# Softmax in rows: GpSimd divides the probabilities, TensorE turns them in blocks, expert weights come in quarters

### Which function is being tuned?

```python
def _L0_attn_ref(hidden_states, Wq, Wk, Wv, Wo):      # 8 x 512 x 512, 16 heads of 32
    q, k, v = (proj(Wq), proj(Wk), proj(Wv))
    q = q * cos + rotate_half(q) * sin
    k = k * cos + rotate_half(k) * sin
    scores = jnp.einsum('bhqd,bhkd->bhqk', q, k) / math.sqrt(HD)
    scores = jnp.where(causal, -jnp.inf, scores)
    attn = jax.nn.softmax(scores, axis=-1)
    out = jnp.einsum('bhqk,bhkd->bhqd', attn, v)
    out = out.transpose(0, 2, 1, 3).reshape(B, S, H)
    return jnp.einsum('bsh,oh->bso', out, Wo)

def _L0_ffn_ref(x, w_router, w_gate, w_up, w_down, w_sh_gate, w_sh_up, w_sh_down):   # 64 experts, top 4, capacity 64
    ...
    x_ec = xf[tok_ec]
    g = jax.nn.silu(jnp.einsum('ech,ehi->eci', x_ec, w_gate))
    u = jnp.einsum('ech,ehi->eci', x_ec, w_up)
    y = jnp.einsum('eci,eih->ech', g * u, w_down)
    contrib = (y * w_ec[..., None]).reshape(-1, h)
    combined = jnp.zeros_like(xf).at[tok_ec.reshape(-1)].add(contrib)
    ...

xn = _layernorm(x, axis=-1)
x = x + _L0_attn_ref(xn, ...) + _L0_ffn_ref(xn, ...)
```

### What does the change do?

- q and k are no longer split in three; a tile of 128 rows is projected, rotated and turned at once in fp32 (turn), and the four heads of a group lie in the 32-row quarters of the array.
- The scores are computed once, with queries in rows, in three fills of the four ring banks: row tile 3; row tiles 2 and 0; row tile 1. VectorE masks them and takes the extreme as the bias, ScalarE takes the exponentials with their row sums, VectorE inverts the sums, and GpSimd multiplies the probabilities in place by the inverse (divide).
- TensorE turns the ten blocks of 128 x 128 on and below the diagonal for all four heads, six are copied out by ScalarE and four by VectorE, and the values are multiplied with these, one group later. The second scores, the shifts, the matmul by ones and the affine_select are gone.
- The experts' gate and up weights are loaded, and multiplied, in four quarters along the contraction, each with its own semaphore, and block turns stand between the quarters.
- Of the value projections the second stands ahead of the groups, in banks outside the ring.

```diff
-        ring = [bank(f"ring{j}") for j in range(4)]
...
-        qk = sb("qk", [P, 2, NT, H])
+        x_rows = sb("x_rows", [P, NT, H])
...
-        parts = sb("parts", [P, 2, NT, GH, SPLIT], F32R)
...
+        turned = sb("turned", [P, 2, NG, S])
         prob = sb("prob", [P, GH, PW])
-        wo_out = sb("wo_out", [P, NT, H])
...
+        FILLS = ((3,), (2, 0), (1,))
+        POFF = (896, 1024, 512, 0)
+        SOFTMAX_N = NT * GH
+        BLOCKS = ((0, 3), (1, 3), (2, 3), (3, 3), (0, 2), (1, 2), (2, 2), (0, 0), (0, 1), (1, 1))
+        BY_DVE = ((2, 3), (3, 3), (1, 2), (0, 0))
+        BY_ACT = tuple(b for b in BLOCKS if b not in BY_DVE)
+        IN_EA = ((1, 3), (3, 3))
...
+        def fill_blocks(fill):
+            col = 0
+            for t in FILLS[fill]:
+                yield t, col, P * (t + 1)
...
             def gate_up(i, g):
-                sp.wait_ge(gu_full, START + PAIRS * i + g)
-                for ab in range(2):
+                n = PAIRS * i + g
+                for k in range(KC):
+                    if type(n) is not int or n:
+                        sp.wait_ge(gu_full, START + KC * (n - 1) + k + 1)
                     for w in range(2):
-                        sp.dma_start(wgu[:, w, ab], gv[w][bass.ds(i * 2 * PAIRS + (2 * g + ab), 1)]
-                                     .rearrange("e p k i -> p (e k) i")).then_inc(gu_in, 16)
+                        sp.dma_start(wgu[:, w, :, k], gv[w][bass.ds(2 * n, 2), :, k].rearrange("e p i -> p e i"))\
+                            .then_inc(gu_in[k], 16)
...
+                def divide(g, fill):
+                    pool.wait_ge(inv_ready, START + len(FILLS) * (NG * i + g) + fill + 1)
                     take_wait()
...
+                    for t in FILLS[fill]:
+                        part = prob[:, :, POFF[t]:POFF[t] + P * (t + 1)]
+                        last = nc.gpsimd.tensor_tensor(part, part, inv[:, t].unsqueeze(2).to_broadcast([P, GH, P * (t + 1)]),
+                                                       ALU.mult)
+                    last.then_inc(prob_ready, 1)
                 if is_first(i):
                     pool.wait_ge(table_ready, 1)
                     gather(0, 0)
                 scatter(0)
                 add_expert(0, 1)
                 for g in range(NG):
+                    divide(g, 0)
+                    if g:
+                        scatter(g)
                     if g + 2 < PAIRS or more:
                         gather(i, g + 2)
+                    divide(g, 1)
                     if g:
...
                         add_expert(g, 1)
-                    causal(g, 1)
-                add_expert(NG - 1, 1)
+                    divide(g, 2)
                 pool.wait_ge(wo_ready, START + NT * (i + 2))
...
+                def exps(g, fill, heads):
+                    for h in heads:
+                        act.wait_ge(s_read, START + len(FILLS) * GH * (NG * i + g) + GH * fill + h + 1)
+                        for t, col, width in fill_blocks(fill):
+                            nc.scalar.activation(prob[:, h, POFF[t]:POFF[t] + width], ring[:, h, col:col + width], ACT.Exp,
+                                                 scale=-1.0, bias=bias[:, t, h:h + 1],
+                                                 accum_out=total[:, t, h:h + 1]).then_inc(exp_done, 1)
+                def block_out(g, kt, qt):
+                    act.wait_ge(block_full, START + len(BLOCKS) * (NG * i + g) + BLOCKS.index((kt, qt)) + 1)
+                    nc.scalar.activation(block_of(probT, kt, qt), block_bank(kt, qt), ACT.Copy).then_inc(block_by_act, 1)
...
                     expert_rows(0, 0)
                     expert_tanh(0, 0)
                     expert_turned(0, 0)
+                act.wait_ge(added, FIRST + 16 * ADDS * i)
                 for g in range(NG):
                     next_pair = g + 1 < PAIRS or more
...
+                    if g:
+                        block_out(g - 1, 0, 1)
+                        exps(g, 0, range(1))
+                        expert_turned(i, g)
+                        exps(g, 0, range(1, 2))
+                        block_out(g - 1, 1, 1)
+                        exps(g, 0, range(2, GH))
+                    else:
+                        exps(g, 0, range(GH))
+                        value(2)
+                    exps(g, 1, range(2))
+                    if g == 0:
+                        value(3)
+                    block_out(g, 0, 3)
+                    exps(g, 1, range(2, 3))
+                    block_out(g, 1, 3)
+                    exps(g, 1, range(3, GH))
                     if next_pair:
                         expert_rows(i, g + 1)
...
+                    exps(g, 2, range(GH))
+                    block_out(g, 0, 2)
                     if g:
                         heads_out(g - 1)
...
+                def peaks(g, fill):
+                    dve.wait_ge(*full(i, "s", g, fill, GH - 1))
+                    n = len(FILLS) * g + fill
+                    nc.vector.memset(idle[:, n:n + 1], 0.0)
                     for h in range(GH):
...
+                        for t, col, width in fill_blocks(fill):
+                            part = ring[:, h, col:col + width]
                             last = nc.vector.tensor_tensor_reduce(
-                                out=part, in0=part, in1=mask[:, S - width:S], scale=1.0, scalar=-3e38,
-                                op0=ALU.add, op1=ALU.max, accum_out=peak[:, t, 2 * pair + hh:2 * pair + hh + 1])
+                                out=part, in0=part, in1=mask[:, S - width:S], scale=-SCALE, scalar=3e38,
+                                op0=ALU.add, op1=ALU.min, accum_out=bias[:, t, h:h + 1])
                         last.then_inc(s_read, 1)
...
+                def block_out(g, kt, qt):
+                    dve.wait_ge(block_full, START + len(BLOCKS) * (NG * i + g) + BLOCKS.index((kt, qt)) + 1)
+                    nc.vector.tensor_copy(block_of(probT, kt, qt), block_bank(kt, qt)).then_inc(block_by_dve, 1)
+                def inverse(g, fill):
+                    dve.wait_ge(exp_done, START + SOFTMAX_N * (NG * i + g) + exps_through(fill))
+                    first, last = min(FILLS[fill]), max(FILLS[fill])
+                    nc.vector.reciprocal(inv[:, first:last + 1:max(last - first, 1)],
+                                         total[:, first:last + 1:max(last - first, 1)]).then_inc(inv_ready, 1)
+                def heads_low(g):
                     dve.wait_ge(o_hi, START + NG * i + g + 1)
-                    nc.vector.tensor_tensor(xo[1][:, g], t2[:], xo[0][:, g].bitcast(F32), ALU.subtract)\
+                    nc.vector.tensor_tensor(xo[1][:, g], o_bank[:], xo[0][:, g].bitcast(F32), ALU.subtract)\
                         .then_inc(o_lo, 1)
...
+                    peaks(g, 0)
+                    inverse(g, 0)
+                    if g:
                         expert_out(g)
...
+                    peaks(g, 1)
+                    inverse(g, 1)
+                    block_out(g, 2, 3)
+                    block_out(g, 3, 3)
+                    peaks(g, 2)
+                    inverse(g, 2)
                     if g:
...
+                        heads_low(g - 1)
+                    block_out(g, 1, 2)
+                    block_out(g, 0, 0)
                     if g + 1 < PAIRS or more:
                         expert_gate(i, g + 1)
...
+                heads_low(NG - 1)
...
+            def expert_gate_up(i, g, chunks=range(KC)):
+                if chunks[0] == 0:
+                    pe.wait_ge(xeT_ready, START + PAIRS * i + g + 1)
+                    pe.wait_ge(ye_ready, START + PAIRS * i + g)
+                for k in chunks:
+                    pe.wait_ge(gu_in[k], START + 32 * (PAIRS * i + g + 1))
                     for w, b in ((0, ea), (1, eb)):
                         for ab in range(2):
                             last = nc.tensor.matmul(b[ab * CAP:(ab + 1) * CAP, 0:I],
                                                     xeT[:, k, ab * CAP:(ab + 1) * CAP], wgu[:, w, ab, k],
                                                     start=(k == 0), stop=(k == KC - 1), skip_group_check=True)
-                last.then_inc(gu_full, 1)
+                    last.then_inc(gu_full, 1)
...
+                def scores(g, fill):
+                    for s, value in quad_released(i, "s", g, fill):
+                        pe.wait_ge(s, value)
+                    banks = [bank_of("s", g, fill, h) for h in range(GH)]
+                    if g == 0 and fill == 0:
+                        pe.wait_ge(turn_ready, START + 2 * NT * (i + 1))
+                    for t, col, width in fill_blocks(fill):
+                        for h, b in enumerate(banks):
+                            d = slice(HD * h, HD * (h + 1))
+                            last = nc.tensor.matmul(b[:, col:col + width], turned[d, 0, g, t * P:(t + 1) * P],
```

(181 more changed lines are left out.)

302 lines of the change are left out of this document (58 added, 244 removed).

### What did one profiled run look like?

One profiled execution on the slowest core, in us unless ns is written; L12 is line 12 of the kernel. 1 busy time (PEld: TensorE's weight loads), 2 busy tenths in 40 slices (PEclk: granted clock), 3 DMA queues, 4 the chain that ended last, 5 costly groups with the idle time before them and its releaser, 6 DMA issues.

```text
span 1499.7 us, 26201 instructions
## 1 busy us (share of the span) xinstructions
PE 1415.6 (94%) x8808; PEld 976.9 (65%) x8808; DVE 1011.1 (67%) x2722; ACT 488.3 (33%) x905; POOL 514.7 (34%) x1000
## 2 busy tenths in 40 slices
PE   6999999698999999999999999999999999999995
PEld 5878888574557655766575657565756675567553
DVE  4888887564857685668566846674768476847682
ACT  2222212013531453144314431443154315331532
POOL 0365465512521252135213421342143214321421
PEclk9999999899999999999999999999999999999998
DMA  5242431517763375337534752475247514761532
GB/s 191 85 141 98 142 125 58 193 14 229 235 213 75 120 232 195 78 132 229 182 77 144 236 171 69 144 249 165 62 145 255 168 53 158 243 176 42 183 99 35
DMA packets 140092, 219.15 MB, mean 146 GB/s; under 512 B 19152, under 2 KB 86224, under 8 KB 139936
## 3 DMA queue, kind: packets, MB, share of 16 engines
q1 hardware_dynamic: 123824, 191.75, 37.0%
q0 software_dynamic: 16144, 25.74, 9.4%
HBM read 183.77 MB, written 33.98 MB: 145 GB/s over the span
## 4 chain that ended last, share of the span: by engine, by line
PE 55%; issue 17%; DVE 3%; ACT 2%; POOL 2%; DMA 1%; DVEq 0%; POOLq 0%; ACTq 0%
PE ring L1157 8%; PE ea L1134 6%; PE ring L57 6%; PE ring L1237 6%; PE ring L1172 5%; PE eb L1134 5%; PE sum_bank L1202 5%; PE ring L1186 5%; PE o_bank L1202 5%; PE eb L1222 5%; DVE stack_q L1104 2%; DMA out_rows<-ye,now_s 1%; ACT stack_q L972 1%; PE ea L1142 1%; ACT prob L945 1%
## 5 line engine op out<-in xcount | busy, mean ns | idle before, releaser
L810 POOL TENSOR_TENSOR pool_idle<-pool_zero 128x1 f32<-128x1 f32 x296 | 68.1, 230 | 794.0 <-PE ea L1124 351.8
L1035 DVE CUSTOM_DVE_ANT_0 ring<-ring,mask 128x512 f32<-128x512 f32 (+3 forms) x512 | 234.4, 519 | 55.3 <-issue 55.3
L945 ACT ACTIVATE prob<-ring 128x512 f32<-128x512 f32 x320 | 163.4, 614 | 0.1
L57 PE MATMUL ring<-w_h,xo_h 128*128 128x512 f32 x384 | 154.8, 403 | 2.8 <-DVE xo_l L1058 1.4
L57 PE MATMUL ring<-w_h,xo_l 128*128 128x512 f32 x384 | 151.7, 395 | 0.0
L57 PE MATMUL ring<-w_l,xo_h 128*128 128x512 f32 x384 | 151.4, 394 | 0.0
L77 POOL DMA_INDIRECT slots<-entry,row_u x128 | 135.1, 1055 | 37.3 <-issue 37.3
L1042 DVE RECIPROCAL t<-sum_bank 128x512 f32<-128x512 f32 x32 | 107.4, 3358 | 59.2 <-PE sum_bank L1202 58.4
L1186 PE MATMUL ring<-stack_q,stack_k 98*128 98x512 f32 (+3 forms) x512 | 118.3, 350 | 19.6 <-ACT stack_q L972 10.1
L1157 PE MATMUL ring<-ident,parts 128*96 128x128 f32 x1024 | 123.6, 274 | 8.8 <-POOL parts L857 7.1
L1186 PEld LDWEIGHTS ring<-stack_q,stack_k 98*128 98x128 f32 x512 | 82.1, 188 | 68.9 <-issue 23.5
(11 more groups left out here) (157 smaller groups left out, 2613.3 us busy)
## 6 DMA issues: line engine op xcount, KB each, us to landing
wgu<-in_w_gate SPq DMA_DIRECT2D x64, 768.0 KB, 6.6
wgu<-in_w_up SPq DMA_DIRECT2D x64, 768.0 KB, 8.7
wdn<-in_w_down SPq DMA_DIRECT2D x64, 768.0 KB, 6.1
x_in<-in_x SPq DMA_DIRECT2D x8, 1024.0 KB, 6.0
xn_rows<-xn SPq DMA_DIRECT2D x8, 1024.0 KB, 4.5
out_rows<-y_out SPq DMA_DIRECT2D x32, 256.0 KB, 2.0
qk<-xn_rows SPq DMA_DIRECT2D x8, 1024.0 KB, 12.2
out_rows<-wo_out POOLq DMA_DIRECT2D x8, 1024.0 KB, 9.7
```

The lines of the kernel that those rows point to most:

```text
L57: last = nc.tensor.matmul(out, left(a, c), right(b, c), start=(m == 0), stop=(m == len(terms) - 1))
L945: nc.scalar.activation(to, scores, ACT.Exp, scale=SCALE).then_inc(exp_done, 1)
L1035: last = nc.vector.tensor_tensor_reduce(out=part, in0=part, in1=mask[:, S - width:S], scale=1.0, scalar=-3e38, op0=ALU.add, op1=ALU.max, a ...
```

### How fast was the old version?

| what | value |
|---|---|
| time, median of 3 | 1506.64 us (1503.8 to 1506.95) |
| profiled execution: its own time, its span | 1501.36 us, 1499.7 us |
| TensorE matmul (PE), busy | 1415.6 us, 94% |
| VectorE (DVE), busy | 1011.1 us, 67% |
| ScalarE (ACT), busy | 488.3 us, 33% |
| GpSimd (POOL), busy | 514.7 us, 34% |
| DMA | 219.15 MB, mean 146 GB/s |
| exponential of 128x512 on ScalarE (line 945), 320 of them | mean 614 ns |
| granted TensorE clock, mean over the span | 0.992 |

### Faster or slower?

The edit cost 16.5% of the run time.

| | before | after |
|---|---|---|
| time, median | 1506.36 us (1503.8 to 1506.95) | 1751.97 us (1745.17 to 1765.74) |
| ratio | 1 | 1.1646, 95% interval 1.1569 to 1.1722 |
| span of the profiled execution | 1499.7 us | 1743.5 us |
| VectorE, ScalarE, GpSimd busy | 67%, 33%, 34% | 45%, 34%, 36% |
| mean granted TensorE clock | 0.992 | 0.912 |

A forecast was written before the change was run, and what follows sets the result against it. Each head group was taken as one serial chain of about 30 us; four groups take about 120 instead of 96 us, plus 2.8 ahead, minus about 1 at the tail: 25 us for each of eight sequences, predicting 1700 us, range 1600 to 1790.

The forecast's parts named there:

- Serial groups: Each head group becomes one serial chain across the engines: about 30 us against 24.86, and against 20.50 for the last.
- the second fill's sums: In a head group, the row sums of the second score fill were forecast ready at about 15.3 us.
- the wait and the gather: Before GpSimd's second division: two VectorE block copies, TensorE's turning of expert rows and GpSimd's gather take 4 us more.
- the division until the next block: GpSimd's second division in a head group, 2048 elements, was forecast at 4.3 us before the last blocks.
- the last four blocks with the weight quarters: At a group's end, TensorE's four blocks between four gate and up weight quarters take about 6 us.
- The division's price: GpSimd's second division of 2048 elements takes 4.3 us, from affine_select's 535 ns for 256.
- TensorE's saved work: In an inner head group TensorE's work falls from 24.37 to about 18 us, a gain expected not to be seen.
- Ahead of the groups: Before each sequence's head groups, a value projection of some 2.8 us moves in.
- The clock: A lower granted TensorE clock in the new gaps could add to the loss; no size was given.
- The strongest rival: In the groups, GpSimd multiplies twice as fast and copies hide: group 23 us, kernel 1485 us; faster had chance 0.10.
- the rival's other half: In the head groups, copies hide between the reductions; no separate size, part of the 23 us group and 1485 us kernel.

### Why was the prediction right, and where it was short?

The kernel took 1751.97 us where 1700 was predicted, with 1600 to 1790 as the range; it became 245 us slower, where 193 were forecast. **The main cause is the order of GpSimd's program: the gather of the next expert rows stands ahead of the second division and waits until TensorE has turned the rows gathered before, which it does only behind two block copies, and the blocks that TensorE needs next wait for that division. With the gather put behind the division, and all work kept, the kernel took 1629 us: 122 of the 245 us.**

- *Serial groups: right.* The prediction laid the group out as one chain of about 30 us: scores, reductions, exponentials, block copies, gather, division, blocks. The trace of the kernel after has 30.54 us for an inner group, at a granted clock of 0.89, against 24.86 before, and the gather's wait is there (GpSimd idle for 3.86 us while the inverse sums lay ready). In sum the groups grew by 192 us, as forecast, if the first expert pair's 12.4 us of matmuls, which moved out of the first group, are left aside. That the length hits so closely is in part luck, for the terms miss both ways: the second fill's sums were there 13.9 us into the group (15.3 forecast), the wait and the gather took 4.5 us (4 forecast), the division until the next block 3.9 (4.3 forecast), and the last four blocks with the weight quarters 8.25 (6 forecast), 1.6 of them by the clock.
- *The division's price: the size was right, its part was not.* 4.3 us were taken for 2048 elements, from a neighbouring operation's row; one row of 2048 took 3.60, and the second division, in two pieces, 3.74. But the division by itself isn't what costs. Cut to one column it gave 110 us as long as the gather stood ahead of it (1642 us), since the chain passed through it; with the gather and the first scaling moved, cutting it gave the kernel nothing (1588 against 1586 us).
- *TensorE's saved work: too hopeful.* The estimate was 18 us a group; in a group that ran at full clock, with the gather and the first scaling moved, it is busy for 20.85 of 25.08 us.
- *Ahead of the groups: the term that was missing.* The prediction had 2.8 us a sequence for a moved value projection, 22 in all; these stretches grew by 72.9 us, 12.4 of them by the first expert pair's matmuls, which only moved there. It didn't price that VectorE's scaling of the first expert pair had moved ahead of the rotations, where it waits for the store of the sequence before (6.82 us in the third sequence). With that alone put back the kernel took 1717 us, 35 less, and in the seven later sequences these stretches stood 3.2 us each above before: the 2.8 us for the value projection were about right.
- *The clock: named and left out of the sum.* The kernel before ran its groups at 1.00; the kernel after ran most of its groups at 0.84 to 0.94. With TensorE's waits filled by extra matmuls the clock of an inner group was 1.00, the group took 28.96 instead of 30.54 us, and the kernel 1694 us, 58 less. The page "TensorE: Matmul & The Clock Gate" of the Trainium skill (Part 1, "What's actually happening") says that the throttled state is the default and activity releases it; this pair of runs agrees.
- *The strongest rival* was a GpSimd twice as fast with all copies hidden, 1485 us. Even with nearly no division and with the gather and the scaling moved the kernel took 1588 us. The copies stayed in their places there, so the rival's other half was not tested.

With the gather behind the second division and the scaling behind the rotations the kernel took 1586 us, 80 above before. By the windows of its profiled execution (1591 us) the groups are 59 us above those of before and the stretches ahead of them 37, with 8 won at the end; 12 of the 37 are the first pair's matmuls again. An estimate of the clock's share: the 24 groups behind the first of each sequence take 635.8 us against 562.5, and the four of them that ran at 1.00 took 24.97 us in the mean. If all did, they would take 599 us, so about half of these 73 us goes with the clock. Most of the other half is the last group of a sequence, which took 20.9 us before and 24.9 at 1.00. No run here raised the clock of that kernel, so this share is read from its groups and not tested.

### What carries over to other kernels?

Taking work from the engine that bounds a stretch is worth only as much as the other engines' programs let through: follow one round of the loop through each engine's order, and look for an instruction with a distant dependence, such as a gather or a scaling that waits for a store, that stands ahead of one on the loop's path. Moving it adds no work and can be worth more than the arithmetic next to it: here the move gave 122 us, and removing nearly the whole division in place of it 110. A link on the chain of waits is worth only what it leads the next way by: with the gather and the scaling moved the first division lay on the chain with 3.56 us, and ScalarE, the first to want its result, had waited 0.43 us for it. And a TensorE that has been given waits may also lose its clock, so the price of a wait can be more than its length: here the blocks behind the second division took 8.25 us in place of the 6.67 that they took with the waits filled.

### What was not expected of the hardware?

- TensorE's last blocks and weight quarters of a group ran slower where they stood behind waits. In the kernel after the stretch from 760.40 to 763.60, behind a wait of 2.50 us at 757.95, has a mean granted clock of 0.61, and the next 2.6 us have 1.00 (the two levels are 1.2 and 2.4 GHz). With the waits filled by extra matmuls the same work ran at 1.00 throughout. Windows of the kernel after, in us; the last three numbers are the granted clock, the DMA share and GB/s:

```profile
760.40:763.60 3.20, 3.20 (x15) 1.45 (x13) 0.74 (x2) 0.00 (x0) 1.28 (x1) 0.61 0.75 194
763.60:766.20 2.60, 2.60 (x18) 1.30 (x17) 0.00 (x0) 1.07 (x2) 0.00 (x0) 1.00 0.69 210
```

- GpSimd multiplied 2048 fp32 elements a partition by a broadcast column in 3.62 us (mean of 32). The Trainium skill's "GPSIMD Engine Reference" (section 3.1) gives 4497 ns for a two-input add of that length, so here the measurement is a fifth lower; no run here multiplied two full inputs of that length.
- An exponential that also sums its row carries a second instruction on ScalarE, ACTIVATION_READ_ACCUMULATOR, of 209 ns: 512 of them make 106.9 us of ScalarE's time, though ScalarE is busy for a third of the span only.
